# Order of the gathers, weight loads and activation reloads around the attention-to-FFN hand-over of a fused transformer layer

## The diff under test

Six moves, all of them in the order of issues and waits; no arithmetic changes. GpSimd asks for the first three pieces of proj_w as soon as the convolution is out of its buffers (`dve_ev` 48), behind the wv load; wo is asked for after piece 11 and not ahead of piece 0; the first residual pieces are asked for after the last proj_w piece and not between the last three. The residual of pieces 30 and 31 is asked for ahead of the FFN weights 1 and 2. SyncE asks for the reloads of tasks 16 to 23 one by one, as tasks 5 to 12 finish, and not all at once. VectorE works on the statistics of the last layernorm (`fin(3)`) before `lnout(15)` and not after it.

```diff
@@ vector_prog
     lnout(13)
     lnout(14)
+    fin(3, 0, 1)
     lnout(15)
-    fin(3, 0, 1)
     fin_rstd(3)
@@ gpsimd_prog
-    g.wait_ge(S['pe_qkv'], 48)
-    g.wait_ge(S['wld'], 48)
-    g.dma_start(M.wo, wmat(M.d_wo)).then_inc(S['wld'], 16)
     rows = lambda n: bass.IndirectOffsetOnAxis(ap=M.c_perm[:, n:n + 1], axis=0)
...
-    for n in range(32):
+    def project(n):
         if n >= 3:
             g.wait_ge(S['pe_pw'], n - 2)
         g.indirect_dma_start(M.pwstage[:, n % 3, :], None, M.d_pw[:, :],
                              rows(n)).then_inc(S[f'pwg{n % 3}'], 16)
-        if n >= 29:
-            residual(n - 29)
+
+    g.wait_ge(S['dve_ev'], 48)
+    for n in range(3):
+        project(n)
+    g.wait_ge(S['pe_qkv'], 48)
+    for n in range(3, 32):
+        project(n)
+        if n == 11:
+            g.dma_start(M.wo, wmat(M.d_wo)).then_inc(S['wld'], 16)
+    for p in range(3):
+        residual(p)
@@
     weights(0)
     for p in range(3, 32):
         residual(p)
-        if p == 30:
-            g.wait_ge(S['pe_pj'], 56)
-            weights(1)
-            weights(2)
+    g.wait_ge(S['pe_pj'], 56)
+    weights(1)
+    weights(2)
     g.wait_ge(S['pe_pj'], 64)
@@ sync_prog
     for n in range(16, NT):
+        if n < NR:
+            y.wait_ge(S['pe_dn'], n - 11)
         if n >= NR:
             y.wait_ge(S[f'sct{(n - NR) % 8}'], 32 * ((n - NR) // 8 + 1))
         y.dma_start(M.R[:, n % NR, :, :],
```

## The computation

```python
# attention layer, then post-layernorm; x: (8192, 4096)
h = conv1d(x, conv_w, taps=3) + conv_b            # 4096 -> 3072 = q|k|v, 1024 each
q, k, v = (split(h) @ wq, wk, wv) + biases        # 16 heads of 64
o = softmax(causal(q k^T / 8)) v                  # inside blocks of 128 tokens
a = (o @ wo + bo) @ proj_w + proj_b               # 1024 -> 4096
x = layernorm(x + a)
# headed FFN on permuted features, then post-layernorm
t = x[:, perm].reshape(8192, 16, 256)
t = gelu(einsum('bhd,hdm->bhm', t, up))           # 256 -> 1024 per head
t = einsum('bhm,hmd->bhd', t, down)               # 1024 -> 256 per head
x = layernorm(x + t.reshape(8192, 4096)[:, argsort(perm)])
```

## Where the time went without the edit

| what | before |
|---|---|
| time, median of 3 runs | 1492.49 us (1488.84 to 1498.85) |
| profiled execution | 1497.46 us; span of the slowest core 1495.9 us |
| spans of the other cores | 1472.1 to 1489.1 us |
| PE / DVE / ACT / POOL busy | 84% / 59% / 40% / 12% of the span |
| PE busy in 829-849, 849-930, 1112-1130, 1163-1285 us | 1.93 of 20, 53.15 of 81, 0.79 of 18, 112.53 of 122 us |
| granted PE clock in the same stretches | 0.66, 0.79, 0.59, 1.00 |
| DMA share and GB/s in 1110-1120, 1150-1160, 1220-1230 us | 1.01 and 185; 1.00 and 185; 0.00 and 0 |
| eight matmuls of an FFN up product (L382), at 1129.75 and at 1141.66 us | 3.57 and 1.94 us |
| SyncE's reloads `AR<-y` issued in 1090-1300 us | 8, 42.3 us from issue to landing |

### Its profile

The page is one execution under the profiler, slowest core; times in us unless marked ns, Lnnn a source line. Parts: engine busy times, 40 slices in busy tenths (PEclk is TensorE's granted clock), DMA queues, the critical chain, the costliest instruction groups (busy, mean ns, idle before and its releaser), DMA issues.

```text
span 1495.9 us, 19010 instructions; the slowest of 8 cores (1472.1 to 1495.9 us)
## 1 busy us (share of the span) xinstructions
PE 1257.5 (84%) x6224; PEld 566.5 (38%) x6224; DVE 878.9 (59%) x1093; ACT 591.7 (40%) x632; POOL 180.9 (12%) x202
## 2 busy tenths in 40 slices
PE   2668999999999999999999466799977899888800
PEld 0223444444444444444344356443322333333300
DVE  5997676676676666666510376123442545567784
ACT  1112333333333333333255255344534776766600
POOL 1000000000000000000000134034440000022264
PEclk9879999999999999999999787799997999999955
DMA  8875877878777777777860666144799960474243
GB/s 273 284 254 152 232 229 229 234 218 234 230 227 232 228 224 232 226 231 232 172 104 0 97 88 101 42 113 127 227 218 192 204 119 1 78 154 148 99 155 126
DMA packets 57232, 260.41 MB, mean 174 GB/s; under 512 B 7024, under 2 KB 7056, under 8 KB 52144
## 3 DMA queue, kind: packets, MB, share of 16 engines
q1 hardware_dynamic: 34560, 184.60, 40.9%
q0 software_dynamic: 22576, 74.60, 24.7%
HBM read 274.90 MB, written 25.17 MB: 201 GB/s over the span
## 4 chain that ended last, share of the span: by engine, by line
PE 72%; DVE 9%; DMA 6%; issue 6%; ACT 4%; POOL 1%; DVEq 1%; another core or an unknown queue 0%; ACTq 0%; POOLq 0%; SPq 0%
PE PS L219 42%; PE PS L359 7%; PE PS L243 6%; PE PS L396 6%; PE PS L382 5%; PE PS L315 2%; PE PS L336 2%; ACT AR L723 2%; DVE AR L571 2%; DMA AR<-xT,c_perm 2%; DMA AR<-y 1%; DMA AR<-proj_w,c_perm 1%; DVE AR L498 1%; DVE AR L445 1%; DVE AR L446 1%
## 5 line engine op out<-in xcount | busy, mean ns | idle before, releaser
L219 PE MATMUL PS<-AR 128*128 128x512 bf16 x3072 | 684.2, 387 | 60.4 <-DVE AR L446 55.0
L219 PEld LDWEIGHTS PS<-AR 128*128 128x128 bf16 x3072 | 304.5, 99 | 439.6 <-issue 91.0
L636 ACT ACTIVATE AR<-AR 128x1024 bf16<-128x1024 f32 x192 | 202.9, 1057 | 505.1 <-PE PS L219 491.5
L483 DVE TENSOR_TENSOR AR<-AR 128x512 bf16<-128x512 f32 x192 | 132.9, 692 | 147.0 <-PE PS L219 138.4
L382 PE MATMUL PS<-AR 128*128 128x512 bf16 x512 | 127.5, 389 | 40.6 <-DVE AR L586 17.2
L723 ACT ACTIVATE AR<-PS 128x1024 bf16<-128x1024 f32 x128 | 124.3, 1021 | 83.7 <-PE PS L382 81.2
L478 DVE TENSOR_TENSOR AR<-AR 128x512 f32<-128x512 f32 x192 | 132.7, 691 | 40.9 <-DVE AR L484 21.2
L484 DVE TENSOR_TENSOR AR<-AR 128x512 bf16<-128x512 f32 x192 | 131.4, 684 | 0.0
L586 DVE SCALAR_TENSOR_TENSOR AR<-PS,AR 128x512 f32<-128x512 f32 x64 | 47.6, 749 | 117.8 <-PE PS L359 91.8
L359 PE MATMUL PS<-AR 128*128 128x512 bf16 x512 | 115.7, 380 | 1.1 <-ACT AR L686 1.1
L396 PE MATMUL PS<-AR 128*128 128x512 bf16 x512 | 115.7, 379 | 1.0 <-DVE AR L563 1.0
(11 more groups left out here) (83 smaller groups left out, 998.5 us busy)
## 6 DMA issues: line engine op xcount, KB each, us to landing
AR<-conv_w SPq DMA_DIRECT2D x192, 768.0 KB, 5.9
AR<-ffn POOLq DMA_DIRECT2D x23, 1024.0 KB, 22.3
AR<-xeo SPq DMA_DIRECT2D x16, 1026.0 KB, 8.8
y<-AR SPq DMA_DIRECT2D x16, 512.0 KB
AR<-y SPq DMA_DIRECT2D x16, 512.0 KB, 12.1
AR<-wq POOLq DMA_DIRECT2D x1, 2048.0 KB, 26.5
AR<-wk POOLq DMA_DIRECT2D x1, 2048.0 KB, 17.3
AR<-wv POOLq DMA_DIRECT2D x1, 2048.0 KB, 17.6
```

The lines of the kernel that those rows point to most:

```text
L219: mm = t.matmul(M.bank((c % 2) * 4 + j), M.U[:, i % 2, u, k, :], M.V[:, g * 4 + k, j, :], start=(i % 8 == 0 and k == 0) if c > 1 else (g = ...
L483: v.tensor_add(M.Uf[:, i % 2, 2, :], M.tsum, w[:, 2, :])
L636: s.activation(M.Uf[:, i % 2, 0:2, :], M.wstage[:, i % 3, 0:2, :], AF.Identity).then_inc(S['act_u'], 1)
```

## Timing with the edit

Run time went down by 1.4%.

| | before | after |
|---|---|---|
| time, median of 4 runs each | 1492.03 us (1488.84 to 1498.85) | 1472.24 us (1467.74 to 1474.67) |
| ratio after / before | | 0.9858, 95% interval 0.9814 to 0.9902 |
| profiled execution, slowest core | 1495.9 us | 1472.7 us |

What follows compares the result with a forecast made beforehand. Where the change acts, TensorE was taken to be held by GpSimd's DMA queue, which works in issue order. Attention 6, first FFN task 17 and tail 2 made 25 us off 1492.5: 1467 us, 8 times in 10 between 1460 and 1477.

Steps and rivals of the forecast that it cites:

- The two small terms inside that part: First FFN task: 3 us won back on two half-clock up products; up to 3 us lost at task 1.
- The 3 us set against it: Task 1 of the FFN: weights 1 and 2 come a few us later, costing up to 3 us.
- The early start: Start of attention: with first proj_w pieces fetched during the q/k/v stage, the first step starts some 14 us earlier.
- The term that was too small: Attention, piece 12 of proj_w: it now stands behind wo, a new stall of 8 to 9 us.
- The 2 us hoped for at the end of attention: Last attention steps, where residual gathers crowded them: perhaps 2 us more gained.
- Tail: End of the kernel: `lnout(15)` fills the 2.5 us in which DVE waits for the square root, 2 us gained.
- attention's 5 to 6 us: Attention: net gain of 5 to 6 us from a start 14 us earlier less a new stall at piece 12.
- the 3 us for the clock: First FFN task: two up products no longer at half clock (3.57 against 1.94 us) win back 3 us.

## Looking back

### Why the prediction was right in the whole and wrong in a part

**The main cause: one transfer behind two larger ones.** GpSimd's queue carried FFN weights 1 and 2 (1024 KB each) ahead of the last 512 KB of the residual, which the last sum, and through it the first up product, needed at once. On the slowest core the two loads were issued from 1101.72 us on and the residual's two gathers at 1103.19 and 1105.40 us; VectorE was ready for them at 1110.0 us and got them at 1128.2 us, and TensorE stood 17.2 us. The change issues the residual first, and the wait is 0.52 us; over the eight cores the gap between the last projection matmul and the first up product fell from 17.3 to 1.7 us. With that swap alone in the old kernel the ratio to before was 0.9854 (0.9762 to 0.9946) and the span, as a mean over the cores, 15.5 us shorter; the whole change gave 0.9858 and 16.4 us. With that swap alone undone the ratio was 0.9972 (0.9929 to 1.0015). The prediction gave this part about 17 us; it measured 15.6 us in the gap, less 0.9 us in the tasks behind it, so 14.7 us.

The Trainium skill, in "DMA: Bandwidth & Descriptors", section "Two DMAs through the same engine are not ordered", says that within one queue of a DMA engine descriptors start in order. The trace agrees as to what it means for a kernel: the two loads landed after 18.1 us in the median, and the residual behind them landed last, 15.5 to 18.2 us after VectorE was ready for it on the eight cores.

**The two small terms inside that part were both wrong, and it was luck that they cancelled.** The prediction added 3 us because the first up products would no longer run at half clock (3.57 against 1.94 us for eight matmuls). Half clock did not go away, it moved from the first pair of up products to the second: 1.89 us for the first, and, after a wait of 2.60 us, 3.12 us for the second. On the first pair it had cost nothing, because the first GELU cannot start before ScalarE is through its two passes over the last sums and the table load, 3.32 us after the first up product in either kernel. On the second pair it does cost, because ScalarE then waits for TensorE. Five of the eight cores had their second pair at full clock before the change (1.94 us) and none has it after, so the way from the first up product to the first down product grew from 12.2 to 13.1 us in the mean. In place of 3 us won, about 0.9 us is lost. The 3 us set against it, weights 1 and 2 landing later, did not appear either: TensorE waited for no weights.

**Attention: right in mechanism, wrong in size, and the net is about nothing.** The prediction had the first step start 14 us earlier because three pieces of proj_w are fetched ahead of it, and a new stall of 8 to 9 us at piece 12, which now stands behind wo; net 5 to 6 us. The early start came: on core 0 the first softmax transposes (L284) start 6.7 us after the first scores product and not 20.7, and in the mean over the cores the lead is 12.8 us. Counting steps from 0, step 5 of core 0 still leads, 36.3 against 49.6 us. Step 6, behind the new stall, stands at 55.0 against 54.9 us. The whole lead is gone in one step. The new wait is 11.3 us on core 3 and 9.7 to 13.3 us on the others, 11.9 us in the mean.

The term that was too small is the stall, because the time to reach piece 12 was too long. It was read as 11.8 us, from GpSimd's issues of pieces 11 and 15 in the kernel before. But GpSimd asks for piece 15 only when TensorE is through its transposes of piece 12, and TensorE had started on them at 884.97 us, 1.8 us ahead of that issue at 886.79. So the old trace itself has 10.0 us. After the change it was 868.07 - 859.52 = 8.55 us, since the groups of eight just ahead of piece 12 took 0.61 us where they had taken 1.06. wo itself behaved as assumed: piece 12 was there 19.85 us after wo's issue, and the old first piece 20.4 us after it. The stall is the difference, 19.85 - 8.55 = 11.30 us, and not 20.4 - 11.8 = 8.6. Against a mean lead of 12.8 us that leaves under 1 us.

With the old attention order put back into the changed kernel the stage took 115.7 us, with the new order 115.3 us on the same chip; another such pair has 117.1 and 115.8 us, and before and after the whole change it is 116.4 and 117.2 us. From 0.8 us lost to 1.3 us won, this is about nothing. With seven eighths of wo left out the stage took 103.0 us. So the wo load costs this stage some 12 us in both places tried; to move it is not to hide it.

**The 2 us hoped for at the end of attention were not there.** After the change all six residual gathers follow the last proj_w piece at 930 to 937 us. On die 0 (cores 0 to 3) VectorE then waits 4.7 to 8.2 us for "remote" (the profile names no instruction or DMA of the core that ended the wait), where its longest such wait before had been 1.8 to 4.8 us, and attention grew from 118.8 to 120.6 us. On die 1 (cores 4 to 7), which has no such wait, attention took 114.0 us before and 113.9 us after. So the stage's 0.8 us come from die 0, where this wait is, but the wait is not what used up the lead. What it waits for was not tried and stays open; on core 3 the wait ends at 941.0 us, just after the gathers' traffic does.

**Tail.** Working out the last statistics ahead of one more output pass was given 2 us. The stage shortened by 2.5 us on every core. With the residual's swap alone it stayed at 25.2 us, and in all kernels with the new order of the statistics it was 22.7 us.

**Reloads one by one.** They were said to keep the DMA queues free for weights, with no gain of their own. Put back to all at once, they landed after 31.1 us and not after 12.2, and the mean span over the cores was 1462.4 us, against 1463.2 for the changed kernel. They lie off the path. The same page of the Trainium skill, section "Issuing engines are not separate DMA queues", says that transfers of all issuing engines interleave on the same 16 DMA engines; the trace agrees, since the weights on GpSimd's queue landed after 34.6 us and not 29.8 when SyncE's reloads ran among them. But a slower landing costs only where somebody waits.

**The sum.** Forecast 25 us, measured 19.8 us at the slowest core and 16.4 us in the mean over the cores of the profiled executions. The terms as measured there are 14.7 us for the first FFN task, 2.5 us for the tail and -0.8 us for attention, which is 16.4 us; the other stages change by 0.8 us or less and cancel. The step that failed is attention's 5 to 6 us, together with the 3 us for the clock; the time still came out inside the range because the first FFN task carries most of the sum and was near, 14.7 for 17 us. What the slowest core gained beyond the mean is scatter of single cores as far as can be seen: in the profiled executions core 3, slowest in both, gained 23.2 us, of which 16.7 us in the gap (18.3 to 1.6) and 4.6 us in the tasks (278.0 to 273.4), which grew by 0.9 us in the mean.

### What to carry to other kernels

When a small transfer that the next instruction needs shares a queue with large ones that are needed later, issue the small one first; look in the waits for a DMA wait much longer than such a transfer takes elsewhere, and read the queue's issue order ahead of it. A big load put in the middle of a stream of small gathers that is only three deep is not hidden: it takes back what its old place cost, less what the ring holds, and that slack has to be measured from the issue of the load to the moment its successor is needed, not to a later issue that waits for it. When a stall goes, ask where the clock will be low next, and whether anybody waits for that group. Test each part of a change of many parts alone: here one of six moves carried the result, the statistics added 2.5 us, and the largest rearrangement, that of attention, was worth about nothing.

### What the runs showed of the hardware that was not expected

- A stall can be cut and the granted clock still fall, at a place where it costs more. After idling 0.52 us ahead of the first pair of up products and 2.60 us ahead of the second, the second ran wholly or in part at half clock on all eight cores (2.60 to 3.56 us for eight matmuls). With the two weight loads put back ahead of the residual, and the stall of 16.29 us back on core 7, the first pair took 3.54 us and the second 1.94 us. The way to the first down product was 13.0 us in the first case and 11.4 us in the second, because the low clock fell on the pair that nobody waits for.
- After a long stall the clock can be back for the second pair or not: with idle times of 14.8 to 17.7 us ahead of the first, the second pair took 1.94 us on five cores of the kernel before and 3.57 us on three.
- In attention eight of TensorE's transposes take 0.61 us at full and 1.06 us at half clock, and the two alternate within a few steps of 5.3 to 6.6 us. The granted clock on core 3 after the change was 0.61 in 835 to 850 us and 0.77 in 850 to 867 us.
